# Rows kept as float16 halves and turned by transposing DMAs, in an attention and mixture-of-experts kernel

### What does this kernel compute?

```python
x = x + cross_attention(layernorm(x), ctx, ctx, mask, WQ, WK, WV, WO)
y = layernorm(x)
weights, chosen = top_k(softmax(y @ router_w), 4)
weights = weights / sum(weights)
h = gelu(einsum("bsd,edh->bseh", y, up_w))
experts = einsum("bseh,ehd->bsed", h, down_w)
out = x + sum(weights * take(experts, chosen))
```

### What was edited?

The normalised rows of a pair are split into float16 halves before they are turned: ScalarE makes the high half, VectorE the low half, side by side in one tile. A transposing DMA turns both halves for the router, and the same tile is stored to memory, so that a gathered row holds its two halves in as many bytes as the float32 row had. Each gathered tile is turned by one transposing DMA on SyncE's queue, one at a time, into the buffers that the up products read. The TensorE transposes of these rows and the copies and subtractions behind them are gone. The two halves of the router's list products share one bank, where they had one each. Other hunks, which rename the uses of the banks and drop the calls, are left out.

```diff
-SPLIT_USES = ("z", "p0", "p1", "xn", "x2")
-LIST_USES = ("list0", "list1", "last0", "last1", "last_ranks")
+SPLIT_USES = ("z", "p0", "p1", "xn")
+LIST_USES = ("list", "last", "last_ranks")
...
-    normed = nc.dram_tensor("normed", (TOKENS, D), F32, kind="Internal").ap()
+    normed = nc.dram_tensor("normed", (TOKENS, 2 * D), F16, kind="Internal").ap()
...
-        x2t_hi = sb("x2t_hi", [P, DC, TOK], F16)
-        x2t_lo = sb("x2t_lo", [P, DC, TOK], F16)
+        x2h = sb("x2h", [P, 2, 2, D], F16)
+        x2t = sb("x2t", [P, 2, 2, DC, SEQ], F16)
...
-        rows = sb("rows", [P, 2, 2, D], F32)
-        xn, x2n = rows[:, 0, :, :], rows[:, 1, :, :]
+        xn = sb("xn", [P, 2, D], F32)
         y_bias = sb("y_bias", [P, 2, D], F32)
+        x2n = y_bias
...
-        xt_hi, xt_lo = (moving[:, k, :, :, :].rearrange("p n c t -> p (n c t)") for k in range(2))
+        xt = moving[:, :, :, :, :].rearrange("p k n c t -> p (k n c t)").rearrange(
+            "p (a s h c t) -> p a s h c t", a=2, s=2, h=2, c=DC)
 
         bv_hi, bv_lo = (a[:, :, :].rearrange("p b d -> p (b d)").bitcast(F16) for a in (y_bias, x2))
-        gathered = rows_in
+        gathered = rows_in[:, :, :, :].rearrange("p a b d -> p (a b d)").bitcast(F16).rearrange(
+            "p (a s n) -> p a s n", a=2, s=2)
...
+            def x2_out(i):
+                sp.wait_ge(x2_done, i)
+                apart(sp)
+                sp.dma_start(two(out_rows, i - 1), x2[:, :, :]).then_inc(x2_stored, 16)
+
+            def halves_out(i):
+
+                sp.wait_ge(x2_split, i)
+                apart(sp)
+                sp.dma_start_transpose(x2t[:, :, :, :, :].rearrange("p b h c t -> p (b h c) t"),
+                                       x2h[:, :, :, :].rearrange("p b h d -> p (b h d)")).then_inc(x2_turned, 16)
+                sp.dma_start(two(normed_rows, i - 1), x2h[:, :, :, :].rearrange("p b h d -> p b (h d)")).then_inc(normed_stored, 16)
+
+            def turn(t):
+
+                sp.wait_ge(gather_done, 16 * places(t + 1))
+                if t >= 1:
+                    sp.wait_ge(xt_turned, 16 * t)
+                if t >= 2:
+                    sp.wait_ge(up_full, 4 * (t - 2) + 4)
+                apart(sp)
+                sp.dma_start_transpose(xt[:, t % 2, 0:subs(t), :, :, :].rearrange("p s h c t -> p (s h c) t"),
+                                       gathered[:, t % 2, 0:subs(t), :].rearrange("p s n -> p (s n)")).then_inc(xt_turned, 16)
...
-                    sp.wait_ge(x2_done, i)
-                    apart(sp)
-                    sp.dma_start(two(out_rows, i - 1), x2[:, :, :]).then_inc(x2_stored, 16)
-                    if real_pair(i, 0):
-                        sp.dma_start(x_res[:, :, :], two(x_rows, i)).then_inc(res_loaded, 16)
-                    sp.wait_ge(x2n_done, 2 * i)
-                    apart(sp)
-                    sp.dma_start(two(normed_rows, i - 1), x2n[:, :, :]).then_inc(normed_stored, 16)
+                    x2_out(i)
+                    sp.dma_start(x_res[:, :, :], two(x_rows, i)).then_inc(res_loaded, 16)
+                    halves_out(i)
...
-            trip(PAIRS)
+            sp.wait_ge(proj_full, 3 * STEPS)
+            turn(0)
+            turn(1)
+            x2_out(PAIRS)
+            turn(2)
+            halves_out(PAIRS)
+            for t in range(3, TILES):
+                turn(t)
...
-                pe.wait_ge(t_lo_done, t_use(i, 2, "x2") + 1)
+                pe.wait_ge(x2_turned, 16 * i)
                 if isinstance(i, int) and i == 1:
                     pe.wait_ge(rt_ready, 1)
                 for b in range(2):
-                    tok = slice(b * SEQ, (b + 1) * SEQ)
                     for c in range(DC):
-                        last = three(dst[:, b * EXPERTS:(b + 1) * EXPERTS], x2t_hi[:, c, tok],
-                                     x2t_lo[:, c, tok], rt_hi[:, c, :], rt_lo[:, c, :], c == 0, c == DC - 1)
+                        last = three(dst[:, b * EXPERTS:(b + 1) * EXPERTS], x2t[:, b, 0, c, :],
+                                     x2t[:, b, 1, c, :], rt_hi[:, c, :], rt_lo[:, c, :], c == 0, c == DC - 1)
...
+            def lists(i, g, kind):
 
                 dst = open_t(i, g, kind)
-                pair = PAIRS - 1 if kind in ("last0", "last1") else i - 2
+                pair = PAIRS - 1 if kind == "last" else i - 2
                 pe.wait_ge(spread_ready, pair + 1)
                 pe.wait_ge(in_row_ready, pair + 1)
                 for b in range(2):
-                    for k in range(EXPERTS // 2):
-                        n = b * EXPERTS + half_of * (EXPERTS // 2) + k
+                    for k in range(EXPERTS):
+                        n = b * EXPERTS + k
                         last = pe.matmul(dst[:, k * 3 * BLOCKS:(k + 1) * 3 * BLOCKS], in_row[:, n, :],
...
-                if "x2" in bank_uses(i, g):
-                    dst = open_t(i, g, "x2")
-                    pe.wait_ge(x2n_done, 2 * i)
-                    x_transpose(dst, x2n, t_full)
...
-            def gathered_transpose(t):
-                pe.wait_ge(gather_done, 16 * places(t + 1))
-                if not isinstance(t, int) or t > 0:
-                    pe.wait_ge(xt_ready, t)
-                src = gathered[:, bass.ds(t % 2, 1), :, :].rearrange("p a b d -> p (a b) d")
-                if isinstance(t, int) and t == 0:
-                    pe.wait_ge(scored, 8 * STEPS)
-                    x_transpose(up_bank[3], src, xt_full)
-                    return
-                if isinstance(t, int) and t == 1:
-                    pe.wait_ge(z_done, STEPS)
-                x_transpose(xt_bank, src, xt_full, subs(t))
+            def xt_part(t, low_part, c):
+
+                return xt[:, bass.ds(t % 2, 1), 0:subs(t), low_part, c, :].rearrange("p a s t -> p (a s) t")
...
-                    pe.wait_ge(xt_ready, t + 1)
-                side, width = (t % 2) * (DC * TOK), subs(t) * SEQ
+                    pe.wait_ge(xt_turned, 16 * t + 16)
+                if isinstance(t, int) and (t, q) == (0, 2):
+                    pe.wait_ge(scored, 8 * STEPS)
+                width = subs(t) * SEQ
                 for n in range(2):
                     for c in range(DC):
                         col = c * HIDDEN + (2 * q + n) * P
                         last = three(up_bank[q][:, n * TOK:n * TOK + width],
                                      e_flat[:, bass.ds(base + col, P)], e_flat[:, bass.ds(base + (MAT + col), P)],
-                                     xt_hi[:, bass.ds(side + c * TOK, width)], xt_lo[:, bass.ds(side + c * TOK, width)],
+                                     xt_part(t, 0, c), xt_part(t, 1, c),
...
-            gathered_transpose(0)
...
-                gathered_transpose(t + 1)
...
+            def x2_high(i):
+
+                act.wait_ge(x2n_done, 2 * i)
+                if not isinstance(i, int) or i >= 2:
+                    act.wait_ge(normed_stored, 16 * (i - 1))
+                    act.wait_ge(x2_turned, 16 * (i - 1))
+                act.activation(x2h[:, :, 0, :], x2n[:, :, :], ACT.Copy).then_inc(x2_hi_done, 1)
...
-            def xt_high(t):
-
-                act.wait_ge(xt_full, t + 1)
-                side, width = (t % 2) * (DC * TOK), subs(t) * SEQ
-                src = up_bank[3] if isinstance(t, int) and t == 0 else xt_bank
-                if width == TOK:
-                    act.activation(xt_hi[:, bass.ds(side, DC * TOK)], src[:, :], ACT.Copy).then_inc(xt_hi_done, 1)
...
+            def x2_low(i):
+
+                dve.wait_ge(x2_hi_done, i)
+                dve.tensor_tensor(x2h[:, :, 1, :], x2n[:, :, :], x2h[:, :, 0, :], ALU.subtract).then_inc(x2_split, 1)
...
-            def xt_low(t):
-                dve.wait_ge(xt_hi_done, t + 1)
-                side, width = bass.ds((t % 2) * (DC * TOK), DC * TOK), subs(t) * SEQ
-                if isinstance(t, int) and t == 0:
-                    dve.tensor_tensor(xt_lo[:, side], up_bank[3][:, :], xt_hi[:, side], ALU.subtract).then_inc(xt_ready, 1)
-                elif width == TOK:
-                    dve.tensor_tensor(xt_lo[:, side], xt_bank[:, :], xt_hi[:, side], ALU.subtract).then_inc(xt_ready, 1)
...
-                    pool.wait_ge(xt_full, t - 1)
+                    pool.wait_ge(xt_turned, 16 * (t - 1))
```

More of the change, by code:

```diff
@@ L88, in bank_uses @@
     if isinstance(i, int) and i == PAIRS:
-        return (["z", "p0", "p1"], ["z"], ["ranks", "x2"],
-                ["logits", "last_ranks", "list0", "list1", "last0", "last1", "table0", "table1", "table2"])[group]
+        return (["z", "p0", "p1"], ["z"], ["ranks"],
+                ["logits", "last_ranks", "list", "last", "table0", "table1", "table2"])[group]
     uses = []
@@ L98, in bank_uses @@
     if group == 3 and real_pair(i, -2):
-        uses += ["list0", "list1"]
+        uses.append("list")
     if group == 0 and real_pair(i, 1):
@@ L103, in bank_uses @@
         uses.append("ranks")
-    if group == 2 and real_pair(i, -1):
-        uses.append("x2")
```

(108 more changed lines are left out.)

### What does the profiler show before the change?

One profiled execution on the slowest core, in us unless ns is written; L12 is line 12 of the kernel. 1 busy time (PEld: TensorE's weight loads), 2 busy tenths in 40 slices (PEclk: granted clock), 3 DMA queues, 4 the chain that ended last, 5 costly groups with the idle time before them and its releaser, 6 DMA issues.

```text
span 786.1 us, 22366 instructions
## 1 busy us (share of the span) xinstructions
PE 713.6 (91%) x7291; PEld 621.3 (79%) x7292; DVE 477.3 (61%) x1456; ACT 463.2 (59%) x1180; POOL 337.2 (43%) x359
## 2 busy tenths in 40 slices
PE   4889989898888889768998999999999999999985
PEld 3678878787787878657887888888888888888774
DVE  4767888888878788885666656444453333334322
ACT  4677868677677677554574565565644444444332
POOL 3103035446363728072544455345545544444422
PEclk9999999999999999988999999999999999999999
DMA  8301121030303011012343443344223322332221
GB/s 290 138 10 69 61 76 56 16 110 8 107 20 107 20 53 40 1 42 86 78 108 88 103 87 72 86 108 107 37 44 53 53 40 41 52 47 37 39 35 21
DMA packets 31671, 52.03 MB, mean 66 GB/s; under 512 B 4128, under 2 KB 26400, under 8 KB 29440
## 3 DMA queue, kind: packets, MB, share of 16 engines
q0 software_dynamic: 13632, 18.62, 14.4%
q1 hardware_dynamic: 16832, 24.27, 9.3%
q10 hardware_dynamic: 1152, 8.39, 3.2%
HBM read 37.77 MB, written 13.50 MB: 65 GB/s over the span
## 4 chain that ended last, share of the span: by engine, by line
PE 69%; DVE 15%; issue 7%; ACT 6%; DMA 1%; DVEq 1%; SPq 0%; POOLq 0%; POOL 0%; ACTq 0%
PE bank L496 21%; PE bank L497 19%; PE bank L498 19%; PE bank L542 3%; PE bank L536 3%; PE bank L512 2%; DVE rows L1170 2%; PE bank L528 2%; DVE probs L1137 2%; ACT pt L919 1%; DVE pt L1120 1%; DVE bn L1158 1%; DVE zt_lo L1120 1%; DVE v_lo L1147 1%; DVE lead L1213 1%
## 5 line engine op out<-in xcount | busy, mean ns | idle before, releaser
L496 PE MATMUL bank<-moving,e_w 128*128 128x256 f16 (+1 forms) x880 | 234.8, 269 | 10.0 <-issue 4.6
L498 PE MATMUL bank<-moving,e_w 128*128 128x256 f16 (+1 forms) x880 | 234.7, 269 | 0.0
L497 PE MATMUL bank<-moving,e_w 128*128 128x256 f16 (+1 forms) x880 | 234.2, 268 | 0.0
L1498 DVE TENSOR_TENSOR pt<-probs 128x512 f16<-128x512 f32 (+1 forms) x156 | 100.4, 644 | 213.7 <-ACT probs L1050 213.7
L1827 POOL DMA_INDIRECT out<-y_rows,place_id x71 | 116.2, 1637 | 197.6 <-DVE y_rows L1519 181.6
L1049 ACT ACTIVATE probs<-bank 128x512 f16<-128x512 f32 (+1 forms) x156 | 87.3, 559 | 179.4 <-PE bank L498 179.3
L496 PE MATMUL bank<-e_w,probs 128*128 x568 | 155.2, 273 | 2.6 <-DVE y_rows L1519 2.1
L497 PE MATMUL bank<-e_w,probs 128*128 x568 | 155.2, 273 | 0.0
L498 PE MATMUL bank<-e_w,pt 128*128 x568 | 154.8, 273 | 0.0
L496 PEld LDWEIGHTS bank<-moving,e_w 128*128 (+1 forms) x880 | 86.7, 98 | 26.5 <-issue 14.9
L910 ACT ACTIVATE probs<-probs,low 128x128 f32<-128x128 f32 x256 | 99.2, 391 | 7.4 <-DVE low L1137 7.1
(11 more groups left out here) (225 smaller groups left out, 1418.7 us busy)
## 6 DMA issues: line engine op xcount, KB each, us to landing
stage<-in_expert_w SPq DMA_DIRECT2D x8, 1024.0 KB, 4.9
stage<-in_expert_w ACTq DMA_DIRECT2D x8, 1024.0 KB, 5.2
e_w<-in_attn_w SPq DMA_DIRECT2D x3, 768.0 KB, 8.7
rows_in<-in_x SPq DMA_DIRECT2D x8, 256.0 KB, 4.5
rows_in<-in_ctx_t SPq DMA_DIRECT2D x8, 256.0 KB, 2.7
x_res<-in_x SPq DMA_DIRECT2D x8, 256.0 KB, 2.8
out<-x SPq DMA_DIRECT2D x8, 256.0 KB, 2.2
normed<-rows SPq DMA_DIRECT2D x8, 256.0 KB, 2.2
```

What stands on the lines that cost most here:

```text
L496: pe.matmul(dst, left_hi, right_hi, start=first, stop=False, skip_group_check=check)
L497: pe.matmul(dst, left_hi, right_lo, start=False, stop=False, skip_group_check=check)
L498: return pe.matmul(dst, left_lo, right_hi, start=False, stop=last, skip_group_check=check)
L1498: dve.tensor_tensor(act_lo[:, q, :, 0:width], act_f[:, q % 2, :, 0:width], act_hi[:, q, :, 0:width], ALU.subtract).then_inc(act_ready, 1)
```

### What were the times without the change?

| | |
|---|---|
| time, median of 3 runs | 791.76 us (791.13 to 791.92) |
| the profiled execution | 787.8 us, span 786.1 us |
| TensorE busy | 713.6 us, 91% of the span |
| VectorE busy | 477.3 us, 61% |
| ScalarE busy | 463.2 us, 59% |
| GpSimd busy | 337.2 us, 43% |
| granted TensorE clock, mean | 0.980 of full speed |
| chain that ended last | PE 69%, DVE 15%, issue 7%, ACT 6%, DMA 1% |
| DMA moved | 52.03 MB, 66 GB/s in the mean |

### What was predicted before the run?

The prediction took TensorE to set the pace in the expert stage, so work leaving it shortens the kernel. Sum: 791.8 - 17 - 4 - 4 + 3 + 3 = 773 us, between 758 and 800.

### Faster or slower?

The edit saved 1.5% of the run time.

The changed kernel takes 779.29 us (778.34 to 780.59) against 791.65 us before, a ratio of 0.9846 with a 95% interval of 0.9827 to 0.9864. It is 12.4 us faster, a change of 1.5%, inside the range and 6 us above the likeliest time.

A forecast was written before the change was run, and what follows sets the result against it.

The forecast's parts named there:

- TensorE sets the pace of the expert stage: Expert stage: down products, 155.2 us busy, show 2.6 us idle ahead, so work leaving TensorE shortens the kernel.
- the gathered tiles' transposes give 17 us: Expert stage: removing 142 transposes of gathered tiles, at 0.47 us per set of four, gains 35.5 x 0.47 = 17 us.
- the router's transposes give 4 us: Router: removing its half of the 64 other row transposes, in eight pairs at 0.47 us a set, gains 4 us.
- their waits 4 more: Waits for normalised rows ahead of row transposes, 21.0 us for inputs and router: 4 us gained, the rest moved.
- a turn takes 4 to 7 us: Transposing DMA of 256 KB: estimated at two to three times a plain store's 2.2 us, so 4 to 7 us.
- 3 us at tile 0: Expert stage, first tile: its turn comes straight behind its gather and is not hidden, costing 3 us.
- 3 us for the router: Router: a 5 us turn against 4.07 us of slack costs about 0.5 us in each of seven pairs, 3 us.
- turns of 12 to 13 us: Slower case: turns beside gathers and scatters pace tiles, router products wait some 8 us; about 860 us, slower chance 0.21.

### Why was the prediction right in its time, and wrong in where it came from?

The main cause: of the 12.4 us, about half came from the list products' sharing one bank, and not from any transposing DMA. With that sharing alone put into the kernel before, it took 784.1 us against 790.7, 6.6 us less; with it alone taken out of the changed kernel, that took 785.6 us against 779.3, 6.3 us more. All the transposing DMAs together, with the lists in two banks, are worth 790.7 - 785.6 = 5.1 us. The traces, one execution of each kernel, show where (us; a trip is one pair's four slots, 0 to 3, and an eviction is VectorE's reading of a tile's down product out of its bank):

| stretch | before | sharing alone | transposing DMAs alone | both |
|---|---|---|---|---|
| slot 2 of a trip | 9.35 | 9.35 | 8.81 | 8.80 |
| slot 3 of a trip | 13.51 | 12.27 | 13.46 | 12.26 |
| five trips of the attention stage | 213.26 | 206.83 | 210.71 | 203.38 |
| from there to the eviction of tile 0 | 58.04 | 60.80 | 57.96 | 62.26 |
| from there to the eviction of tile 4 | 48.94 | 47.47 | 47.38 | 45.47 |
| from there to the eviction of tile 30 | 293.04 | 293.04 | 293.15 | 293.13 |

The two parts add up, and neither shortens tiles 4 to 30. The kernels with one bank, sharing alone and both, lose 2.8 and 4.2 us of their gain on the way to tile 0; a longer wait for its rows (told below) is part of it, the rest stays open. The mean granted clock goes with the banks too, 0.970 to 0.980 in the runs with two and 0.979 to 0.988 in those with one, and how much of the 6.6 us comes by it is open; but slot 3 is 1.24 us shorter with the sharing alone in two trips that both had a granted clock of 1.00 (2.4 GHz).

**That TensorE sets the pace of the expert stage, so that the gathered tiles' transposes give 17 us: this step failed.** From tile 5 to tile 31 the time was 293.0 us with them and 293.1 us without. TensorE was busy for 392.0 of the 405 us from 375 to 780 us, but one instruction further on another wait stood ready to take the place of the transposes: the down products of a tile need the output bank that VectorE evicts for the tile before, and the transposes had covered that eviction. In a tile before, 12 down products are followed by four transposes and 12 up products, and the next down product starts without a wait. The eviction that it needs (L1519) ended at 620.03 us, only 0.13 us ahead of it:

```profile
618.29 0.27 PE L498 MATMUL bank<-e_w,pt 128*128 x1
618.40 0.60 PE L542 MATMUL bank<-ident,rows_in 128*128 128x128 f32 x4
...
619.16 0.87 DVE L1519 TENSOR_SCALAR y_rows<-bank,place_gate 128x256 f32 x2
...
620.04 0.27 PE L498 MATMUL bank<-moving,e_w 128*128 128x256 f16 x1
620.16 0.28 PE L496 MATMUL bank<-e_w,probs 128*128 x1
```

After the change the 12 up products are through 0.45 us sooner, but the eviction ends at 612.10, and the down product starts 0.57 us behind the start of the last of them instead of 0.12:

```profile
610.38 0.27 PE L525 MATMUL bank<-e_w,pt 128*128 x1
...
611.23 0.87 DVE L1503 TENSOR_SCALAR y_rows<-bank,place_gate 128x256 f32 x2
...
611.68 0.27 PE L525 MATMUL bank<-moving,e_w 128*128 128x256 f16 x1
612.25 0.28 PE L523 MATMUL bank<-e_w,probs 128*128 x1 [0.29 <-DVE y_rows L1503]
```

From the last down product of the old tile to the first of the new, that is 620.16 - 618.29 = 1.87 us before and 612.25 - 610.38 = 1.87 us after: the same. VectorE first made a low half of the gelu and only then evicted. With those two exchanged the changed kernel took 770.3 us, 9.0 us less; the kernel before, with the same exchange, took 791.0 us against 790.7. So the removal did free time, which was lost again in a new wait: ahead of the down products TensorE stood 10.5 us after the change and 2.1 before.

**That the lists' shared bank is worth nothing: this was the term that was missed.** The sum had no entry for it, although the diff shows it. Both list products held the two transpose banks until VectorE had read them, behind four steps of the router, and TensorE's transposes of z (the attention's result) at the head of the next trip stood 1.9 us for it. With one bank they do not wait, and the transposes of the probabilities wait 1.6 us, later. In a pair of the attention stage the sharing alone saves 42.10 - 40.89 = 1.21 us, all of it in slot 3.

**That the router's transposes give 4 us and their waits 4 more: the first was right, the second was not.** With the transposing DMAs alone, slot 2, in which these transposes stood, is 0.54 us shorter, which makes an estimate of about 4 us for eight pairs. Of the 21.0 us of idle time ahead of row transposes, 19.1 us are still there after, ahead of the inputs' transposes, so at most 2 us of waiting were the router's. The 5.1 us of the DMAs as a whole leave room for little besides.

**That a turn takes 4 to 7 us and costs 3 us at tile 0 and 3 us for the router: nearly right in length for the tiles, too long for the router, and neither cost is seen.** A turn landed in 4.1 us for tiles and 3.1 us for the router, against 2.3 us for a plain store of the same size. At tile 0 TensorE waited 4.5 us for it, where it had waited 2.2 us for the gather; but with the shared bank alone it waited 4.3 us for the gather, and with the transposing DMAs alone 2.1 us for the turn:

```profile
PE bank L543 <- DMA rows_in<-normed,place_id: 4.3, 1, 4.3
```
```profile
PE bank L526 <- DMA moving<-rows_in: 2.1, 2, 1.2
```

The changed kernel with VectorE's eviction moved forward waited 2.6 us at the same place, so one execution does not price the turn there. For the router the prediction set a turn of 5 us against 4.07 us of slack, which is 0.93 us a pair and not the 0.5 that it counted; in fact its products never waited, and the turn of one pair had landed some 3 us before they began. The Trainium skill, "Advanced Engine Details and Errata", section X-Bar Transpose (TRN2), says that transposing DMAs are as fast as regular ones; at 256 KB the turns here, 3.1 to 4.1 us, were slower than the plain store with 2.3 us and within the 2.7 to 4.5 us of the plain loads.

**That turns of 12 to 13 us could pace the tiles and make the kernel slower: it did not happen.** The longest turn took 5.4 us in a tile of 11.2.

That the predicted sum of 773 us came near the measured 779.3 was luck: two errors were of opposite sign. What the prediction priced was to give 19 us and gave 5.1, mainly because the 17 us counted for the gathered tiles did not come, while the costs were smaller than feared; and 6 to 7 us from the shared bank had not been counted. The chances were less lucky: 0.74 went to a faster kernel and 0.05 to the same time, and a gain of 1.5% is within the 2% that count as the same here.

### What carries over to other kernels?

An engine that is busy for 97% of a stage need not be the only thing that paces it: before work is priced at its full length, look at the next instruction behind it and ask what else that waits for, and when that would be ready without the removed work. Read the small hunks of a diff as well: where a few buffers are taken in turn, one use less can let the next user in, and here that was worth 6.6 us, and the change that gave the diff its name 5.1. When removed work gives nothing, move the producer of the new wait ahead of work that is not urgent; here one line moved in VectorE's program gave 9.0 us.

### What was not expected of the hardware?

In these traces VectorE's eviction starts later behind the last down product in loops than in straight-line code. With the eviction moved ahead of the low half of the gelu in the changed kernel, it began about 0.04 us after the product's end in straight-line tiles (470.32 to 470.36), 0.27 us in the loop of two tiles a trip (514.76 to 515.03) and 0.55 us in the loop of one (602.97 to 603.52); in the straight-line tiles behind the loops it was 0.04 us again:

```profile
470.05 0.27 PE L525 MATMUL bank<-e_w,pt 128*128 x1
...
514.49 0.27 PE L525 MATMUL bank<-e_w,pt 128*128 x1
...
602.70 0.27 PE L525 MATMUL bank<-e_w,pt 128*128 x1
```
```profile
470.36 0.88 DVE L1503 TENSOR_SCALAR y_rows<-bank,place_gate 128x256 f32<-128x256 f32 x2 [1.37 <-PE bank L525]
...
515.03 0.88 DVE L1503 TENSOR_SCALAR y_rows<-bank,place_gate 128x256 f32<-128x256 f32 x2 [1.59 <-PE bank L525]
...
603.52 0.88 DVE L1503 TENSOR_SCALAR y_rows<-bank,place_gate 128x256 f32 x2 [2.48 <-PE bank L525]
```

At 0.55 us the down product waits again, and from tile 20 to tile 30 that move gave next to nothing: a pair of tiles there takes 22.5 us without it and 22.4 with it. In the loops the waits and addresses are worked out from a register, which may be the reason; no run tells it apart from others, so it stays open. Beside it, the turns raised the packets of all DMAs from 31,671 to 77,718 (those under 512 B from 4,128 to 50,176), and the stretch from tile 5 to tile 31 was no longer for it (293.12 us against 293.04).
